# One preparation pipeline in another order: the second picture's prelude and the running sums at chunk 7

## The chip, the core and the metric

The kernel runs on one core of one Trainium2 chip. The core has five engines that work side by side and meet only through semaphores: PE (TensorE, matrix products), DVE (VectorE), ACT (ScalarE, activation functions), POOL (GpSimd) and SP (SyncE, which here only issues DMAs). Each engine takes its instructions strictly in the order in which they were written. The metric is the device time of one execution in microseconds (us); the comparison is between the medians of repeated runs.

## What is computed

Eight pictures (128 channels, 32 x 32 = 1024 tokens each) go through three layers. The reference, cut to what matters:

```python
x = x + attention(group_norm(x))            # 1x1 projections, softmax over 1024 tokens
t = to_tokens(x)                            # (8, 1024, 128)
t = t + mamba(layer_norm(t))                # below
t = t + moe(layer_norm(t))                  # 8 experts, the best 2 of each token
...
def mamba(x):
    zxbcdt = rmsnorm(x) @ W_in.T            # z 256 | xBC 320 | dt 8
    xBC = silu(causal_conv4(xBC) + conv_b)  # 4 taps over time
    dt = softplus(dt + dt_bias)             # step size of each of 8 heads
    dA = exp(dt * -exp(A_log))
    state = state * dA + (dt * x) B         # a scan over 1024 tokens
    y = C state + Dp * x
    return x + rmsnorm(y * silu(z)) @ W_out.T
```

## The kernel before

**Stages.** Three loops over the eight pictures follow each other: attention (up to 294 us in the profile), the state-space scans (about 340 to 700 us) and the experts (to the end). Between the first two lies a prelude that prepares pictures 0 and 1.

**A scan.** The scan of a picture is done in 8 chunks `c` of 128 tokens; `n = 8 b + c` counts the chunks of all pictures. For a chunk PE makes the decay exponents (`decay`, line 919, for chunk n + 2), ACT their exponentials (`decays`, line 1341, tile `dcy`), DVE multiplies by the inner products (`mixed`, line 1805), PE makes the chunk's output (`output_rows`, lines 948 to 960), DVE gates it (line 1865, tile `y_w`), and the normalisation and output product follow two and three chunks later (`mean_square` line 1822, POOL's root line 570, `output` line 1832, `out_product` line 969).

**Preparation beside the scan.** While picture b is scanned, the input of pictures b + 1 and b + 2 is prepared in small parts. Each engine has a table (`pe_parts`, `act_parts`, `dve_parts`, `pool_parts`) of entries (part, arguments, how many pictures ahead, slot). `pieces(b, slot)` is called at slots c - 0.25, c and c + 0.5 and issues the parts with that slot there; for b = 0 `slot_of` adds one to every slot, at most 7.5. So these tables alone fix where a part stands in its engine's order. The parts that matter here, in order of dependence:

- `group(g)` on PE makes the xBC channels of group g (0 and 1: x, 2: B and C); `tap(g)` on ACT (line 1272) copies them with the last tap; `conv(g, k)` on DVE (line 1713) adds tap k = 1, 2, 3, each 1021 to 1023 columns long. In group 2 they have 64 rows, in the others 128.
- `steps` (PE lines 843 and 844, ACT line 1278, DVE lines 1724 to 1728) and `softplus` (ACT lines 1308 and 1310, DVE lines 1735 to 1743) make the step sizes `dts` and `dec_a`.
- `cumulate` (PE, lines 881 to 883) makes running sums of `dec_a`; it waits for `softplus` and for `conv(1, 3)`. `exponents` (DVE, lines 1753 to 1757) copies the sums out and releases ACT's `factors` (lines 1325 and 1328) and, by SP, the DMAs of the rows.
- `gates(k)` (PE, lines 794 to 796 on `w_zh`) makes z. By `gate_order` its half g = 0 is first from picture 2 on; it writes the banks that `factors` reads, so it waits for `factors` (`m_row_factors_ready`). The half g = 1 waits for `conv(2, 3)`.
- `silus` (ACT, lines 1284 to 1296): a table load, silu of the three groups (group 2 after `conv(2, 3)`), silu of the two halves of z, a table load back.

ACT's order at the change of pictures is `decays` of chunk 1', `factors`, `decays` of chunk 2', `silus`, `decays` of chunk 3' (a prime marks the next picture). PE's is `decay` of 2', `gates` first half, the rest of chunk 0', `gates` second half.

**Prelude.** It is written out by hand behind `attended(...)` on each engine. `second_front` places picture 1's last convolutions into the first two chunks.

## Time and profile before

| | us |
|---|---|
| median of 3 runs | 957.86 (954.06 to 958.05) |
| the profiled execution | 954.08 |
| its span, first to last instruction | 952.3 |
| attention, up to | 294 |
| prelude and first scan, 294 to 393 | 99 |
| the scan from 484.98 to 529.30 | 44.32 |

All durations come from the profiled execution, which lies at the low end of the runs. A row of the timeline gives start, length, engine, line and tiles, and in brackets how long the engine stood idle ahead of it and who released it.

### The profile page before, as it was taken

To read this page: it belongs to the slowest core of one execution; us is meant where nothing else is said; L and a number is where in the kernel's file an instruction comes from. 1 tells how busy PE (TensorE), PEld (TensorE's weight loads), DVE (VectorE), ACT (ScalarE), POOL (GpSimd) and SP (SyncE) were. 2 spreads that over 40 slices of the span, in tenths; PEclk is the share of its full clock that TensorE was granted. 3 is DMA by queue.
4 is the path that set the end of the run, shared out by engine and by line. 5 is a ranking of instruction groups with operands and counts; after the bars stand their busy time and mean duration, and the time that the engine had idled before them with its cause. 6 is when DMAs were issued, how large, how long until landed. Compare 5 with 4: busy or idle time off the path is not lost.

```text
span 952.3 us, 18728 instructions
## 1 busy us (share of the span) xinstructions
PE 858.4 (90%) x7086; PEld 670.9 (70%) x7086; DVE 724.0 (76%) x1959; ACT 503.3 (53%) x740; POOL 290.8 (31%) x264
## 2 busy tenths in 40 slices
PE   3788999999998869898989899899789999999997
PEld 2555556656665758686868777776578898888887
DVE  2867677678767686868687787977968889888885
ACT  1524455455557457566575757464335544555453
POOL 0026110110010236354545454647530333033300
PEclk9979999999999879899999999999899999999999
DMA  5641011011100303213030303041000000000001
GB/s 150 192 143 23 1 23 23 1 23 23 23 1 0 77 4 74 48 31 71 8 76 3 78 1 78 1 96 50 2 1 1 24 23 24 1 23 23 24 2 44
DMA packets 30888, 36.07 MB, mean 38 GB/s; under 512 B 4560, under 2 KB 24912, under 8 KB 30800
## 3 DMA queue, kind: packets, MB, share of 16 engines
q1 hardware_dynamic: 29648, 30.68, 13.2%
q10 hardware_dynamic: 1152, 4.19, 1.2%
q8 instruction: 57, 0.93, 0.4%
q14 instruction: 31, 0.25, 0.1%
HBM read 21.50 MB, written 4.98 MB: 28 GB/s over the span
## 4 chain that ended last, share of the span: by engine, by line
PE 58%; DVE 27%; ACT 7%; issue 5%; POOL 2%; SPq 0%; DMA 0%; DVEq 0%; POOLq 0%; ACTq 0%
PE ps L1047 7%; PE ps L715 6%; DVE cacc L1713 5%; DVE acc L1997 5%; PE ps L702 4%; PE ps L794 3%; PE ps L969 3%; PE ps L796 3%; PE ps L669 3%; PE ps L795 3%; PE ps L674 2%; PE ps L691 2%; PE ps L905 2%; PE ps L684 2%; PE ps L919 2%
## 5 line engine op out<-in xcount | busy, mean ns | idle before, releaser
L1997 DVE SCALAR_TENSOR_TENSOR acc<-ps,comb,acc 128x128 f32<-128x128 f32 x512 | 139.8, 343 | 16.2 <-PE ps L1047 15.6
L1400 ACT ACTIVATE hid<-ps,b_f 128x512 f32<-128x512 f32 x128 | 87.2, 687 | 112.2 <-PE ps L796 112.1
L1047 PEld LDWEIGHTS ps<-w_f,hid 128*128 128x128 f32 x1024 | 130.6, 191 | 19.5 <-ACT hid L1400 8.0
L1047 PE MATMUL ps<-w_f,hid 128*128 128x128 f32 x1024 | 136.8, 277 | 5.0 <-ACT hid L1400 4.5
L1570 DVE TENSOR_REDUCE nmax<-ps 128x1 f32<-128x1024 f32 x64 | 78.1, 1220 | 29.7 <-PE ps L674 29.4
L1713 DVE SCALAR_TENSOR_TENSOR cacc<-ps,cw,cacc 128x1023 f32<-128x1023 f32 (+5 forms) x72 | 91.8, 1275 | 9.4 <-ACT cacc L1272 7.7
L1341 ACT ACTIVATE dcy<-ps 128x1024 f32<-128x1024 f32 x64 | 65.2, 1018 | 62.4 <-PE ps L919 62.3
L570 POOL TENSOR_TENSOR srs<-sve,neg_half 128x1 f32<-128x1 f32 x64 | 58.4, 912 | 117.7 <-DVE gram L1822 117.6
L1187 ACT ACTIVATE probs<-ps,nmax 128x1024 f32<-128x1024 f32 x64 | 71.3, 1113 | 39.2 <-DVE nmax L1570 36.5
L1805 DVE SCALAR_TENSOR_TENSOR dcy<-dcy,g_sb 128x1024 f32<-128x1024 f32 x64 | 85.4, 1334 | 0.3
L702 PEld LDWEIGHTS ps<-id_f,probs 128*128 128x128 f32 x512 | 59.0, 142 | 33.0 <-issue 23.3
L1193 ACT ACTIVATE pt<-ps 128x512 f32<-128x512 f32 x64 | 38.1, 595 | 75.4 <-PE ps L702 74.9
L702 PE MATMUL ps<-id_f,probs 128*128 128x128 f32 x512 | 68.8, 277 | 8.8 <-ACT pt L1193 6.7
L518 POOL TENSOR_TENSOR rs<-bve,neg_half 128x16 f32<-128x16 f32 x8 | 23.2, 2903 | 166.0 <-DVE bve L1618 166.0
L969 PE MATMUL ps<-y_w 128*128 128x256 f32 x256 | 69.4, 395 | 4.9 <-DVE X L1832 4.3
L1575 DVE COPY pt<-ps 128x512 f32<-128x512 f32 x64 | 43.8, 685 | 27.3 <-PE ps L702 27.0
L715 PE MATMUL ps<-pt,v_f 128*64 128x512 f32 x256 | 63.8, 613 | 0.0
L1865 DVE TENSOR_TENSOR y_w<-ps,zs 128x256 f32<-128x256 f32 x64 | 26.9, 420 | 47.8 <-PE ps L960 43.5
L794 PE MATMUL ps<-uh,w_h 128*128 128x512 f32 x128 | 61.1, 478 | 0.0
L1272 ACT ACTIVATE cacc<-ps,cb,cw 128x1024 f32<-128x1024 f32 x24 | 28.9, 1205 | 56.8 <-PE ps L796 56.8
L969 PEld LDWEIGHTS ps<-y_w 128*128 128x128 f32 x256 | 48.2, 194 | 15.2 <-DVE X L1832 5.3
L531 POOL TENSOR_TENSOR xdt<-xs,dts 128x256 f32<-128x256 f32 x64 | 54.0, 848 | 15.6 <-PE ps L960 15.6
(214 smaller groups left out, 1865.3 us busy)
## 6 DMA issues: line engine op xcount, KB each, us to landing
c_dec<-exp_dram SPq DMA_DIRECT2D x32, 256.0 KB, 5.4
xc<-in_x SPq DMA_DIRECT2D x8, 512.0 KB, 3.6
q_b<-q_a SPq DMA_DIRECT2D x16, 256.0 KB, 2.8
X<-in_x_tok ACTq DMA_DIRECT2D x8, 512.0 KB, 5.3
c_rep<-cacc SPq DMA_DIRECT2D x32, 128.0 KB, 4.6
out<-o_ch SPq DMA_DIRECT2D x8, 512.0 KB, 2.6
w_f<-in_w SPq DMA_DIRECT2D x2, 512.0 KB, 4.1
cst_f<-in_sel_rows SPq DMA_DIRECT2D x1, 512.0 KB, 4.4
```

The costliest lines, as they stand in the source:

```text
L702: last = nc.tensor.transpose(T[:, h, k * P:(k + 1) * P], probs[:, j % 2, (4 * h + k) * P:(4 * h + k + 1) * P], id_f[:])
L715: last = nc.tensor.matmul(O[e * DV:(e + 1) * DV, h, :], v_f[u][:, k, :], pt[:, k, h * BANK:(h + 1) * BANK], start=(quarter == 0), stop=(qu ...
L794: nc.tensor.matmul(o, lhs[0], rhs[0], start=True, stop=False)
L969: last = nc.tensor.matmul(ps[:, 6 + n % 2, DI:BANK].rearrange("p (k t) -> p k t", k=2), y_w[:, g, k, :], y_w[:, g, k:5:4 - k, :], start=(g ...
L1047: last = nc.tensor.matmul(ps[:, Y_BANKS[n], t * P:(t + 1) * P], hid[n % 2][:, t * P:(t + 1) * P], w2_f[:, e, :], start=True, stop=True)
L1187: nc.scalar.activation(probs[:, j % 2, :].rearrange("p (a n) -> p a n", a=2), S[j % 2], ACT.Exp, bias=nmax[:, j:j + 1], accum_out=rsum[u][ ...
L1341: nc.scalar.activation(dcy[n % 3][:].rearrange("p (a h) t -> p a (h t)", a=2), ps[:, 4:6, :], ACT.Exp).then_inc(m_decay_ready, 1)
L1400: nc.scalar.activation(hid[n % 2][:], ps[:, 4 + n % 2, :], ACT.Gelu, bias=b1_f[:, n // 2:n // 2 + 1]).then_inc(e_hidden_ready, 1)
L1570: nc.vector.tensor_reduce(nmax[:, j:j + 1], S[j % 2], AX_XY, ALU.max, negate=True).then_inc(max_ready, 1)
L1713: ins = nc.vector.scalar_tensor_tensor(cacc[b % 3][0:rows, g, k:N], banks[:, 0:N - k], cw[0:rows, g, DCONV - 1 - k:DCONV - k], cacc[b % 3] ...
L1805: nc.vector.scalar_tensor_tensor(mix[n % 3][:], dcy[n % 3][:], 1.0, g_sb[u][:, c:c + 1, :].to_broadcast([P, NH, P]), ALU.min, ALU.mult).th ...
L1997: done = nc.vector.scalar_tensor_tensor(acc[u][:, tt, :], ps[:, bank, t * P:(t + 1) * P], comb[u][:, tt, e:e + 1], acc[u][:, tt, :], ALU.m ...
```

## The change

It moves instructions and changes no arithmetic: every engine has the same instructions before and after.

```diff
         def gate_order(b):
-            return (1, 0) if b < 2 else (0, 1)
+            return (1, 0) if b < 1 else (0, 1)
...
PE, in attention's last picture, and in the prelude
+                    if j == 6 and last:
+                        steps(0, 0)
...
-            steps(0, 0)
             for h in range(2):
                 group(0, 0, 1, h)
...
-            steps(1, 1)
             inner_products(0, 0)
             for h in range(2):
                 group(1, 1, 0, h)
+            steps(1, 1)
...
PE, scan
-                    if n == 1:
-                        cumulate(1, 1)
...
                         increments(b, u)
+                    if n == 0:
+                        cumulate(1, 1)
...
-                        (group, (1, 1), 2, 4.5), (group, (2, 0), 2, 5.5), (group, (2, 1), 2, 5.5), (cumulate, (), 2, 6.5)]
+                        (group, (1, 1), 2, 4.5), (group, (2, 0), 2, 5.5), (group, (2, 1), 2, 5.5), (cumulate, (), 2, 7)]
...
ACT, scan and prelude
-                    if first and c == 1:
+                    if first and c == 0:
                         factors(1, 1)
...
-                         (shortcut, (4, NT), 1, 5.5), (factors, (), 2, 7)]
+                         (shortcut, (4, NT), 1, 5.5), (factors, (), 2, 7.5)]
...
+            tap(1, 1, 0)
             steps(1, 1)
-            tap(1, 1, 0)
             act.wait_ge(attention_done, 1)
             decays(0)
-            softplus(1, 1)
             tap(1, 1, 1)
             tap(1, 1, 2)
+            decays(1)
+            softplus(1, 1)
             shortcut(0, 0)
-            decays(1)
...
DVE, scan and prelude
-            dve_parts = [("conv", (2, 2), 1, -0.25), ("conv", (2, 3), 1, 0), ("ends", (), 1, 1), ("low", (), 2, 2.75),
+            dve_parts = [("conv", (2, 3), 1, -0.25), ("ends", (), 1, 1), ("low", (), 2, 2.75),
...
-                         ("steps", (), 2, 4.5), ("conv", (1, 1), 2, 5), ("conv", (1, 2), 2, 5),
-                         ("softplus", (0,), 2, 5.5), ("softplus", (1,), 2, 5.5), ("conv", (1, 3), 2, 6),
-                         ("exponents", (), 2, 7), ("conv", (2, 1), 2, 7)]
+                         ("steps", (), 2, 4.5), ("conv", (1, 1), 2, 5), ("conv", (1, 2), 2, 5), ("conv", (1, 3), 2, 5),
+                         ("softplus", (0,), 2, 5.5), ("softplus", (1,), 2, 5.5), ("conv", (2, 1), 2, 6),
+                         ("conv", (2, 2), 2, 7), ("exponents", (), 2, 7.5)]
...
-                for k, at in enumerate((-0.25, 0, 0, 0.5, 0.75, 0.75)):
+                for k, at in enumerate((-0.5, 0, 0, 0.5, 0.75, 1)):
...
-                    if n == 1:
-                        fronts[1]["exponents"]()
...
+                    if n == 0:
+                        fronts[1]["exponents"]()
...
             fronts[1]["low"]()
-            fronts[1]["steps"]()
             fronts[0]["inner"]()
             for k in range(1, DCONV):
                 fronts[1]["conv"](0, k)
             mixed(0)
+            fronts[1]["steps"]()
+            second_front(-0.5)
             fronts[1]["softplus"](0)
             fronts[1]["softplus"](1)
```

**DVE where one scan ends and the next begins** (here scan 2 and scan 3; the piece repeats at each change of pictures from the second on). `ein`, `cth` and `ctl` are `exponents`; `cacc 64x1023`, `64x1022` and `64x1021` are taps 1, 2 and 3 of group 2; `y_w` and `gram` close chunk 7 and then chunk 0'; `dcy` is `mixed` of chunk 1'. Before:

```order
L1753 COPY ein<-ps 128x64 [waits m_rows_read,m_cumulated]
L1754 CAST cth<-ps 64x128
L1755 TENSOR_TENSOR ctl<-ps,cth 64x128 [waits m_dve_step]
L1757 TENSOR_TENSOR ein<-ps,ein 128x64
L1713 SCALAR_TENSOR_TENSOR cacc<-ps,cw,cacc 64x1023 [waits m_tap_ready]
L1865 TENSOR_TENSOR y_w<-ps,zs 128x2x128 [waits m_z_ready,m_y_product,m_dve_step]
L1822 SCALAR_TENSOR_TENSOR gram,sve<-ps,id_mean 128x128 [waits m_rms_ready]
L1713 SCALAR_TENSOR_TENSOR cacc<-ps,cw,cacc 64x1022
L1805 SCALAR_TENSOR_TENSOR dcy<-dcy,g_sb 128x1024 [waits m_decay_ready,m_dve_step]
L1832 SCALAR_TENSOR_TENSOR X<-ps,srs,X 128x128 [waits m_rms_ready]
L1713 SCALAR_TENSOR_TENSOR cacc<-ps,cw,cacc 64x1021
```

Now:

```order
L1714 SCALAR_TENSOR_TENSOR cacc<-ps,cw,cacc 64x1022
L1864 TENSOR_TENSOR y_w<-ps,zs 128x2x128 [waits m_z_ready,m_y_product,m_dve_step]
L1823 SCALAR_TENSOR_TENSOR gram,sve<-ps,id_mean 128x128 [waits m_rms_ready]
L1754 COPY ein<-ps 128x64 [waits m_rows_read,m_cumulated]
L1755 CAST cth<-ps 64x128
L1756 TENSOR_TENSOR ctl<-ps,cth 64x128 [waits m_dve_step]
L1758 TENSOR_TENSOR ein<-ps,ein 128x64
L1714 SCALAR_TENSOR_TENSOR cacc<-ps,cw,cacc 64x1021
L1806 SCALAR_TENSOR_TENSOR dcy<-dcy,g_sb 128x1024 [waits m_decay_ready]
L1833 SCALAR_TENSOR_TENSOR X<-ps,srs,X 128x128 [waits m_rms_ready]
L1864 TENSOR_TENSOR y_w<-ps,zs 128x2x128 [waits m_z_ready,m_y_product]
```

`exponents` stood ahead of taps 1 and 2 of group 2; it now stands behind both and behind `y_w` and `gram` of chunk 7 as well. Tap 3 of group 2 stood behind `mixed` of chunk 1' and stands ahead of it now.

**PE at the same place.** L881 to L883 (now L883 to L885) are `cumulate`; L919 is `decay`, L969 `out_product`, and `w_zh` is the first half of `gates`. Before:

```order
L881 MATMUL ps<-dec_a,tri_f 128x64
L882 MATMUL ps<-dec_a,ones_f 128x64
L883 MATMUL ps<-tri_f,dec_a 64x128
L919 MATMUL ps<-rhs_c,lhs_c 128x512 x2
L969 MATMUL ps<-y_w 128x256 x2
L948 MATMUL ps<-cacc,d_diag 128x128 x2
L953 MATMUL ps<-c_dec,state 32x128 x8
L960 MATMUL ps<-dcy,xdt 32x128 x8
L919 MATMUL ps<-rhs_c,lhs_c 128x512 x2
L794 MATMUL ps<-xh,w_zh 128x512
```

Now:

```order
L921 MATMUL ps<-rhs_c,lhs_c 128x512 x2
L883 MATMUL ps<-dec_a,tri_f 128x64
L884 MATMUL ps<-dec_a,ones_f 128x64
L885 MATMUL ps<-tri_f,dec_a 64x128
L971 MATMUL ps<-y_w 128x256 x2
L950 MATMUL ps<-cacc,d_diag 128x128 x2
L955 MATMUL ps<-c_dec,state 32x128 x8
L962 MATMUL ps<-dcy,xdt 32x128 x8
L921 MATMUL ps<-rhs_c,lhs_c 128x512 x2
L796 MATMUL ps<-xh,w_zh 128x512
```

`cumulate` has moved behind `decay` of chunk 1'. `gates` stands where it stood, behind `decay` of chunk 2' and ahead of chunk 0'.

**DVE in the prelude**, from `xl` of picture 1 on; `dtr` and `dta` are `steps`, `g_sb` is `inner` of picture 0, `dcy` is `mixed` of chunk 0. Before:

```order
L1704 TENSOR_TENSOR xl<-ps,xh 128x1024 [waits m_xh_ready]
L1724 TENSOR_TENSOR dtr<-dtp 128x64 [waits m_dt_copied]
L1725 TENSOR_TENSOR dtr<-dtr,dtb 128x64 [waits m_dve_step]
L1728 SCALAR_TENSOR_TENSOR dta<-dtr 128x64 [waits m_dve_step]
L1770 TENSOR_TENSOR g_sb<-ps,tri_f 128x1024 [waits m_inner_product]
L1713 SCALAR_TENSOR_TENSOR cacc<-ps,cw,cacc 128x1023 [waits m_tap_ready,m_inner_ready]
L1713 SCALAR_TENSOR_TENSOR cacc<-ps,cw,cacc 128x1022 [waits m_dve_step]
L1713 SCALAR_TENSOR_TENSOR cacc<-ps,cw,cacc 128x1021 [waits m_dve_step]
L1805 SCALAR_TENSOR_TENSOR dcy<-dcy,g_sb 128x1024 [waits m_decay_ready]
L1735 TENSOR_SCALAR dtw<-dte 128x64 [waits m_softplus_step]
```

Now:

```order
L1705 TENSOR_TENSOR xl<-ps,xh 128x1024 [waits m_xh_ready]
L1771 TENSOR_TENSOR g_sb<-ps,tri_f 128x1024 [waits m_inner_product]
L1714 SCALAR_TENSOR_TENSOR cacc<-ps,cw,cacc 128x1023 [waits m_tap_ready,m_inner_ready]
L1714 SCALAR_TENSOR_TENSOR cacc<-ps,cw,cacc 128x1022 [waits m_dve_step]
L1714 SCALAR_TENSOR_TENSOR cacc<-ps,cw,cacc 128x1021 [waits m_dve_step]
L1806 SCALAR_TENSOR_TENSOR dcy<-dcy,g_sb 128x1024 [waits m_decay_ready]
L1725 TENSOR_TENSOR dtr<-dtp 128x64 [waits m_dt_copied]
L1726 TENSOR_TENSOR dtr<-dtr,dtb 128x64 [waits m_dve_step]
L1729 SCALAR_TENSOR_TENSOR dta<-dtr 128x64 [waits m_dve_step]
L1714 SCALAR_TENSOR_TENSOR cacc<-ps,cw,cacc 128x1023 [waits m_tap_ready]
```

The three step-size instructions went from ahead of `inner` and group 0's convolutions to behind `mixed`, with the first tap of group 1 between them and `softplus`. On PE the sixteen products of `steps` went likewise from ahead of `inner_products` to behind group 0.

## Rows read from the trace of the kernel before

**Rows 1.** The page's part 4: chain that ended last, shares by engine
```profile
PE 58%; DVE 27%; ACT 7%; issue 5%; POOL 2%; SPq 0%; DMA 0%; DVEq 0%; POOLq 0%; ACTq 0%
```
**Rows 2.** Two scan periods: us, busy (and instructions) of PE, PEld, DVE, ACT, POOL, granted clock, DMA
```profile
437.66:484.98 47.32, 44.00 (x477) 35.18 (x477) 35.52 (x69) 29.25 (x43) 22.71 (x23) 0.93 0.21 40
484.98:529.30 44.32, 40.94 (x477) 33.26 (x477) 35.50 (x69) 29.26 (x43) 22.71 (x23) 1.00 0.20 42
```
**Rows 3.** The waits: engine, line, who released it, us in total, times, longest
```profile
PE ps L881 <- DVE cacc L1713: 12.5, 6, 2.1
```
**Rows 4.** DVE's timeline, scan 2 to 3: start, length, line, tiles
```profile
486.87 0.20 DVE L1757 TENSOR_TENSOR ein<-ps,ein 128x64 f32<-128x64 f32 x1
487.00 1.26 DVE L1713 SCALAR_TENSOR_TENSOR cacc<-ps,cw,cacc 64x1023 f32<-64x1023 f32 x1
...
488.85 1.27 DVE L1713 SCALAR_TENSOR_TENSOR cacc<-ps,cw,cacc 64x1022 f32<-64x1022 f32 x1
490.15 1.65 DVE L1805 SCALAR_TENSOR_TENSOR dcy<-dcy,g_sb 128x1024 f32<-128x1024 f32 x1
...
491.98 1.26 DVE L1713 SCALAR_TENSOR_TENSOR cacc<-ps,cw,cacc 64x1021 f32<-64x1021 f32 x1
```
**Rows 5.** PE's timeline at the same place
```profile
483.99 0.41 PE L881 MATMUL ps<-dec_a,tri_f 128*128 128x64 f32 x2 [2.12 <-DVE cacc L1713]
...
488.04 0.73 PE L919 MATMUL ps<-rhs_c,lhs_c 128*128 128x512 f32 x2
488.61 0.40 PE L794 MATMUL ps<-xh,w_zh 128*128 128x512 f32 x1
...
494.58 0.39 PE L796 MATMUL ps<-xh,w_zl 128*128 128x512 f32 x1
...
498.54 0.73 PE L919 MATMUL ps<-rhs_c,lhs_c 128*128 128x512 f32 x2 [0.63 <-ACT dcy L1341]
```
**Rows 6.** ACT's timeline at the same place
```profile
487.27 0.25 ACT L1328 ACTIVATE expc<-ps 64x128 f32<-64x128 f32 x1
488.81 1.03 ACT L1341 ACTIVATE dcy<-ps 128x1024 f32<-128x1024 f32 x1 [1.28 <-PE ps L919]
489.85 1.28 ACT L1284 ACT_TABLE_LOAD   x1
...
494.24 1.91 ACT L1295 ACTIVATE zs<-ps 128x1024 f32<-128x1024 f32 x2
...
497.46 1.02 ACT L1341 ACTIVATE dcy<-ps 128x1024 f32<-128x1024 f32 x1
```
**Rows 7.** PE, scan 0 to 1: first gates matmul, last gates matmul, granted clock 0.59 between
```profile
394.72 0.77 PE L794 MATMUL ps<-xh,w_zh 128*128 128x512 f32 x1 [0.83 <-ACT expc L1328]
...
403.09 0.39 PE L796 MATMUL ps<-xh,w_zl 128*128 128x512 f32 x1
...
396.00:402.00 6.00, 6.00 (x85) 4.91 (x85) 3.96 (x8) 4.76 (x5) 0.11 (x1) 0.59 0.29 75
```
**Rows 8.** The prelude: PE and, with L1193, L1341, ACT
```profile
295.96 1.07 PE L702 MATMUL ps<-id_f,probs 128*128 128x128 f32 x8 [2.10 <-ACT pt L1193]
298.78 0.59 ACT L1193 ACTIVATE pt<-ps 128x512 f32<-128x512 f32 x1
301.50 3.83 PE L715 MATMUL ps<-pt,v_f 128*64 128x512 f32 x16
325.16 0.28 PE L843 MATMUL ps<-w_dt,xh 128*128 128x16 f32 x1 [2.45 <-DVE xl L1704]
328.13 3.78 PE L905 MATMUL ps<-c_rep,cacc 32*128 32x128 f32 x16
362.09 1.02 ACT L1341 ACTIVATE dcy<-ps 128x1024 f32<-128x1024 f32 x1
```
**Rows 9.** One line of DVE over the span: min, median, max ns; first and last start
```profile
L1725 DVE TENSOR_TENSOR dtr<-dtr,dtb x8: 224/224/2112, 299.8 to 606.6; 128x64 f32<-128x64 f32 x8
```
**Rows 10.** PE's timeline: the same inner products in a scan
```profile
504.52 2.05 PE L905 MATMUL ps<-c_rep,cacc 32*128 32x128 f32 x16
```

## The prediction

> **What bounds the kernel now.** I read the chain that ended last first: PE carries 58% of it, DVE 27%, ACT 7% [rows 1]. So PE sets the pace on the whole, but DVE is late somewhere, and the waits say where: PE's `cumulate` stands idle behind a DVE convolution six times, 12.5 us in all [rows 3], once at each change of pictures in the scans. The table of two scan periods says what else can cost there: they hold the same 477 PE instructions, but one takes 47.32 us at a mean granted clock of 0.93 and the next 44.32 at 1.00 [rows 2]. Then I read one change of pictures engine by engine (scan 2 to 3), because the change turns around just these rows. There DVE works without a pause from the first convolution of group 1 to 493 us; PE waits 2.12 us for it at 483.99 [rows 5]; ACT waits for PE, loads its table at 489.85, and from there its `silus` end in the second table load and the decays at 497.46 [rows 6], for which PE waits 0.63 at 498.54 [rows 5]. So the end of ACT's `silus` sets when the next scan goes on, and a delay of it moves everything behind it by as much.
>
> **The change, part one: the six changes of pictures.** Each engine keeps its instructions; only the order counts.
>
> DVE now runs tap 1 of group 2, `y_w`, `gram` and tap 2 ahead of `exponents`. In the rows these four fill the time from 487.00 to 490.15, 3.15 us [rows 4]. DVE has no pause there that could take them up (tap 3 of group 1, which `exponents` followed before too, only moves ahead of `softplus`), so `exponents` ends at 487.07 + 3.15 = 490.2. ACT's `factors` ended at 487.52, 0.45 behind [rows 6]; now 490.65. Two things hang on it. ACT's decays of chunk 2' stand behind `factors` on ACT: they started at 488.81 and now start at 490.6, 1.8 later, and the table load and all of `silus` with them. PE's first half of `gates` waits for `factors` too: 488.61 becomes 490.7, 2.1 later [rows 5]. Behind it on PE's queue stand all of chunk 0' and the second half of `gates`, for which ACT's last silu waits.
>
> What the change gives at the same place: tap 3 of group 2 ends at about 490.2 + 1.26 = 491.5 and not 493.24 [rows 4], but ACT, 1.8 later itself, only reaches its silu at about 495, so this gains nothing. PE's wait of 2.12 us ahead of `cumulate` goes, wholly or in part, but PE then only waits longer in front of `gates`. It finished decay 2' at 488.77 [rows 5]; with all of the 2.12 gained it would be 486.65. Its new wait is therefore between 1.9 us (nothing gained) and 4.0 (all gained); I take 3.3, nearer to the second, since `cumulate` no longer waits for a convolution. The row factors' DMAs start 3.15 later on SP; they feed the scan after next, some 40 us on, so I cost them at nothing; the c_rep spread queued behind them is held by the same `silus`. Sum: 1.8 us at each of six changes, 10.8. For the first of them (scan 0 to 1), whose slots differ, this is an estimate from the others.
>
> The new wait has a second price. Before, the 2.1 us waits at this place cost the clock once in the five changes from scan 1 on [rows 2]: the period with 0.93. At the first change, where PE waits twice (0.83 shown), the clock fell to its lower level, 1.2 GHz, and first to last product of `gates` took 403.48 - 394.72 = 8.76 us [rows 7], against 494.97 - 488.61 = 6.36 at full clock [rows 5]: 2.4 us, and 3.0 by the two periods [rows 2]. I take 2.5 for each. PE's wait of 2.45 us in the prelude was followed by half speed as well: the inner products behind it took 3.78 us [rows 8] and take 2.05 in a scan [rows 10]. A wait of 3.3 should therefore lose the clock more often than not; I take four of five changes where before had one: 3 x 2.5 = 7.5, with 0 (none more, one less: -2.5) and 10 (all five) as ends. The Trainium skill, TensorE: Matmul & The Clock Gate, section "HAM oscillation — how this bites in real kernels", says that idle stretches between bursts re-throttle PE each time they recur; the one loss in five says that this is not certain at 2.1 us.
>
> **Part two: the prelude.** `steps(0, 0)` goes into the 2.10 us in which PE waits ahead of the last transposes at 295.96 [rows 8]. Its sixteen products take at most the 2.97 us of the same step of picture 1 (325.16 to 328.13, mostly at half speed [rows 8]); at full speed they fit. Group 1 then follows those transposes at once, and what is late next is ACT's last `pt` copy, done at 299.37; the value products start there and not at 301.50: 2.1 us gained [rows 8]. `steps(1, 1)` leaves its place ahead of the inner products, 328.13 - 325.16 = 2.97 us. So the path to group 0's tap and DVE's convolutions is 2.97 shorter; it comes back ahead of `decay(0)`, which waits for the copy of `steps`, but there DVE is busy with those convolutions. Making `exponents` and the first `gates` of picture 1 ready earlier helps only as far as `conv(2, 3)` allows, with which `silus` ends. I take 2.1 + 3.0 = 5.1, and 0.4 for the rest: 5.5 gained by the decays at 362.09 [rows 8]. Ends: 2.1 (only the attention end counts) and 9.8, when the inner products also regain full clock (1.7) and DVE's convolutions meet no wait at all (an estimate of 3).
>
> DVE's moved step sizes are small, 0.22 us each, but once one took 2.11 [rows 9], in the prelude, while POOL multiplied c_dec. The Trainium skill, SBUF — State Buffer, section "Who interferes with whom", says that a DVE instruction with two SBUF inputs and a POOL instruction that reads SBUF exclude each other for the whole instruction. By it they would be blocked again, now beside POOL's xw products, and two such blocks would leave 5.5 - 3.8 = 1.7 us; the row agrees with the rule, but my sum keeps 5.5.
>
> **The sum** on the profiled execution: 954.1 + 10.8 + 7.5 - 5.5 = 966.9. That execution lies 3.8 us under the median of 957.86. I do not add this: the slower runs are likely to have lost the clock at further changes, which the 7.5 already counts.
>
> **Rivals.**
> - *The clock holds.* The delay comes, but PE's idle falls so that no change from scan 1 on loses the clock, and the one loss before (2.5) goes: 954.1 + 10.8 - 2.5 - 5.5 = 956.9, no change. For it: four waits of 2.1 us cost nothing. Against: the new wait is half as long again.
> - *The prelude outweighs the scans.* Its upper end of 9.8, and a held clock: 954.1 + 8.3 - 9.8 = 952.6, and lower with each loss that the prelude is spared. It decides from the point where the prelude gains more than the scans' 8.3. For it: PE ran at half speed behind 325.16 [rows 8, 10]. Against: picture 1's convolutions are still a DVE chain of nine taps.
> - *The order does what PE's waits suggest.* If `factors` were in time, the 12.5 us of [rows 3] would be gained and the prelude's 5.5: 936. Against: `exponents` stands behind 3.15 us of DVE work in a stretch where DVE never pauses.
>
> **How the numbers follow.** Forecast 0.60 (own range 960 to 975), held clock 0.27, prelude outweighs 0.09, waits gained 0.04. About 0.5% (4.8 us) is what a measurement of this kernel can tell from no change; so slower means over 962.6 and faster under 953.1. Of the forecast nearly all is slower; of the held clock a tenth too; of the prelude rival some two thirds are faster: slower 0.62, same 0.28, faster 0.10. The range takes in the forecast's and the held clock's: 955 to 975.
>
> **What would show it.** Right: PE's L881 rows no longer behind a convolution; in their stead a wait of about 3 us on ACT's expc ahead of `gates` at five or six changes; the periods at 46 us where the clock is 1.00 and near 48.5 where it is not; the first silu table load of scan 3 some 1.8 later against its `decay`; the value products 2 us earlier in the prelude. Wrong: periods of 44.3 or less, or a prelude (294 to the first scan's second table load) shortened by more than 10 us.

## The result, and the profile after

The changed kernel takes 967.57 us (966.77 to 968.1) against 956.75 us (954.06 to 958.05) of the kernel before on the same chip: a ratio of 1.0116, interval 1.009 to 1.0142. It is slower, by 10.8 us. The profiled execution took 966.77 us, its span is 965.0 (before 952.3), so the trace has to account for 12.7 us.

PE's waits show the exchange at once. The first view is the list of PE's waits in the changed kernel (engine, tile and line, whom it waited for; us in all, times, longest). The line numbers of PE are two higher than before, those of DVE and ACT one (that of `y_w` is one lower).

```profile
PE ps L796 <- ACT expc L1329: 21.3, 7, 4.2
PE ps L883 <- DVE cacc L1714: 4.4, 1, 4.4
```

The six waits of `cumulate` for a convolution [rows 3] are gone; the one left, of 4.4 us, stands in scan 0, where the second picture's sums now are. PE waits longer than before, now ahead of `gates` for ACT's `factors`. At the change from scan 2 to 3 the three engines read so; first PE (start, length, engine, line, tiles, idle ahead and releaser):

```profile
483.70 0.73 PE L921 MATMUL ps<-rhs_c,lhs_c 128*128 128x512 f32 x2
487.79 0.47 PE L796 MATMUL ps<-xh,w_zh 128*128 128x512 f32 x1 [3.35 <-ACT expc L1329]
488.79 0.58 PE L797 MATMUL ps<-xl,w_zh 128*128 128x512 f32 x1
489.60 1.91 PE L971 MATMUL ps<-y_w 128*128 128x256 f32 x4
```

then DVE,

```profile
484.49 1.26 DVE L1714 SCALAR_TENSOR_TENSOR cacc<-ps,cw,cacc 64x1022 f32<-64x1022 f32 x1
485.79 0.42 DVE L1864 TENSOR_TENSOR y_w<-ps,zs 128x256 f32<-128x256 f32 x1
486.34 0.22 DVE L1754 COPY ein<-ps 128x64 f32<-128x64 f32 x1
486.99 0.20 DVE L1758 TENSOR_TENSOR ein<-ps,ein 128x64 f32<-128x64 f32 x1
```

and ACT:

```profile
487.23 0.26 ACT L1326 ACTIVATE eo<-ein 128x64 f32<-128x64 f32 x1 [5.82 <-DVE ein L1758]
487.55 1.00 ACT L1342 ACTIVATE dcy<-ps 128x1024 f32<-128x1024 f32 x1
488.57 1.28 ACT L1285 ACT_TABLE_LOAD   x1
495.35 1.02 ACT L1296 ACTIVATE zs<-ps 128x1024 f32<-128x1024 f32 x1 [1.63 <-PE ps L798]
496.39 1.28 ACT L1297 ACT_TABLE_LOAD   x1
```

PE had finished decay 2' at 484.4 and stood until 487.79, because DVE ran tap 2, `y_w` and `gram` ahead of `exponents` (`ein`), and ACT's `factors` (`eo`, `expc`) came behind that. A microsecond into `gates` the products become slower (0.58 and 0.63 instead of 0.39, `out_product` 1.91 instead of 1.02): the clock fell to its lower level (the granted clock was 0.50 from 490 to 492). Then ACT's last silu waits 1.63 us for PE.

The scan periods, which were 44.32 us with one of 47.32 [rows 2], are now, cut at PE's decays (duration, busy time of the engines with counts, granted clock, DMA):

```profile
432.04:479.61 47.57, 42.55 (x476) 34.45 (x476) 35.29 (x69) 29.14 (x43) 23.28 (x22) 0.96 0.20 39
479.61:527.15 47.54, 42.52 (x477) 34.41 (x477) 35.29 (x69) 29.14 (x43) 23.29 (x22) 0.96 0.18 39
574.71:622.17 47.46, 42.47 (x476) 34.16 (x476) 35.29 (x69) 29.13 (x43) 23.30 (x22) 0.96 0.19 40
```

In the third the clock held behind the wait for `factors` and fell elsewhere, at 608.

**Where the 12.7 us lie.** I cut every trace at the same four events: PE's first group product of picture 0 (the end of attention), ACT's second table load of `silus` in the first scan, the same load at the sixth change of pictures, and ACT's table load for the experts. The stretches, in us:

| kernel | attention | prelude | six changes | last scans | rest | span | median |
|---|---|---|---|---|---|---|---|
| before | 291.35 | 69.44 | 268.34 | 70.62 | 252.55 | 952.3 | 956.75 |
| after | 289.36 | 66.93 | 283.51 | 72.36 | 252.84 | 965.0 | 967.57 |
| difference | -2.0 | -2.5 | +15.2 | +1.7 | +0.3 | +12.7 | |

Attention is the same program in both; that stretch lay between 289.3 and 293.0 in the runs below. Its 2.0 us go with the clock: from 84 to 86 us the granted clock was 0.50 in the kernel before and 1.00 in the changed one, and over all the traces the stretch is some 2.0 us longer where the clock fell there, and some 1.3 longer where it fell near 20 us. So the prelude gained 2.5 us and the scans lost 16.9.

### The profile page after: what moved, and what is told of

It reads as the page before. It is cut to its first block, busy times and chain, and to the rows that moved or that the text cites. A ratio compares the mean times of both kernels' runs of the same rounds, so it can differ in the third digit from the quotient of the medians.

```text
span 965.0 us, 18723 instructions
## 1 busy us (share of the span) xinstructions
PE 862.1 (89%) x7086; PEld 674.0 (70%) x7086; DVE 721.0 (75%) x1959; ACT 502.4 (52%) x740; POOL 293.8 (30%) x264
## 4 chain that ended last, share of the span: by engine, by line
PE 60%; DVE 25%; ACT 6%; issue 5%; POOL 3%; SPq 0%; DMA 0%; DVEq 0%; ACTq 0%; POOLq 0%
PE ps L1049 7%; PE ps L715 6%; DVE acc L1998 5%; PE ps L796 4%; PE ps L798 4%; PE ps L702 4%; PE ps L797 4%; DVE cacc L1714 3%; PE ps L971 3%; PE ps L669 3%; PE ps L674 2%; PE ps L691 2%; PE ps L907 2%; PE ps L725 2%; PE ps L950 2%
## 5 line engine op out<-in xcount | busy, mean ns | idle before, releaser
L971 PE MATMUL ps<-y_w 128*128 128x256 f32 x256 | 73.5, 413 | 3.7 <-DVE X L1833 3.1
L531 POOL TENSOR_TENSOR xdt<-xs,dts 128x256 f32<-128x256 f32 x64 | 57.0, 895 | 13.0 <-PE ps L962 13.0
L971 PEld LDWEIGHTS ps<-y_w 128*128 128x128 f32 x256 | 49.9, 203 | 15.2 <-DVE X L1833 5.0
```

What stands on the lines that cost most here:

```text
L971: last = nc.tensor.matmul(ps[:, 6 + n % 2, DI:BANK].rearrange("p (k t) -> p k t", k=2), y_w[:, g, k, :], y_w[:, g, k:5:4 - k, :], start=(g ...
```

## Experiments

Each was timed beside the kernel before, whose median was 955.2 to 958.1 from one comparison to the next; the ratios have their intervals.

### The two halves by themselves

The changed prelude, with the sums of the second picture in scan 0, and the old three tables:

```diff
 (changed kernel, with the tables of the kernel before)
-                         (group, (1, 1), 2, 4.5), (group, (2, 0), 2, 5.5), (group, (2, 1), 2, 5.5), (cumulate, (), 2, 7)]
+                         (group, (1, 1), 2, 4.5), (group, (2, 0), 2, 5.5), (group, (2, 1), 2, 5.5), (cumulate, (), 2, 6.5)]
...
```

> The changed prelude (with the second picture's sums in scan 0) in front of the old order of the scans. Theory, from the trace of the changed kernel: the prelude gains 2.5 us (1.55 at the value products, 1.0 behind them), so about 955 against 957.5 of the kernel before. Rival one, the term of the prediction: 5.5 us, so about 952. Rival two: the prelude gains nothing and the 2.5 us lay in the run; then 957.5. In the trace: the decays of the first scan's second table load against the first group product of picture 0 are 66.4 us apart (before 72.4 less what the prelude gains).

949.08 us, ratio 0.9911 (0.9897 to 0.9925): 8.5 us faster than before, more than every theory said. And the old prelude with the new tables:

> The old prelude with the three changed tables of the scans alone. Theory: each of the six changes of pictures costs 2.1 us of wait on the factors and 1.1 us of lost clock, some of the first more: 16 to 19 us, so 973 to 976. Rival (the clock price is hidden or comes from the prelude's new phase): 10.8 us, the delay alone, so 968. In the trace: a wait of 3.3 us on ACT's expc ahead of the gates at five changes, and periods of 47.5 us.

971.67 us, ratio 1.0149 (1.0134 to 1.0164): 14.1 slower. The halves sum to +5.7, both together make +10.8. The stretches of the traces:

| kernel | attention | prelude | six changes | last scans | rest | span |
|---|---|---|---|---|---|---|
| prelude alone | 290.69 | 66.34 | 265.83 | 70.64 | 252.80 | 946.3 |
| scans alone | 292.91 | 69.46 | 280.88 | 72.36 | 253.19 | 968.8 |

In place, the prelude is worth 3.1 us alone and 2.5 with the new tables. The further 2.5 that it gains in the scans alone is clock: its six changes hold one fall less than those of before, and the fall at the first change is shorter (391 to 395 us, where that of before lasted from 394 to 401). With the new tables nearly every change loses the clock whatever the prelude does, so that part is not to be had. The rest of the 8.5 against the trace's 6.0 is that the profiled execution of the kernel before, at 954.08, lies 3.5 us under its median here, and that of this run 1.0 under its own. Where the clock fell in the others, no record tells.

### Exponents back to an early place

One part of the change taken back: the sums of chunk 7 at 6.5, `exponents` ahead of the mix and of tap 2, `factors` at 7. The convolutions stay where the change put them.

```diff
-                         ("conv", (2, 2), 2, 7), ("exponents", (), 2, 7.5)]
+                         ("exponents", (), 2, 6.75), ("conv", (2, 2), 2, 7)]
...
-(cumulate, (), 2, 7)]
+(cumulate, (), 2, 6.5)]
...
-(factors, (), 2, 7.5)]
+(factors, (), 2, 7)]
```

> The changed kernel with one part taken back: exponents at 6.75, ahead of the mix of chunk 0' and of tap 2 of group 2, the cumulated sums at 6.5 and ACT's factors at 7; the convolutions stay where the change put them. Theory (the late exponents hold PE and ACT): the wait ahead of the gates goes at six changes, and with it 2.1 us of delay and 1.1 us of clock at each: 19 us, to 946 to 950. Rival: it is the moved convolutions that hold the silus, so the wait on expc goes but PE waits for the silus in its stead, and the time stays at 963 to 968.

962.27 us, ratio 1.0048 (1.003 to 1.0066). Neither theory: the wait on `factors` is gone, and yet the periods are 47.9 us. A third engine had taken the place. POOL, then PE in this run:

```profile
488.50 1.47 POOL L570 TENSOR_TENSOR srs<-sve,neg_half 128x1 f32<-128x1 f32 x1 [3.47 <-DVE gram L1823]
489.95 1.84 POOL L531 TENSOR_TENSOR xdt<-xs,dts 128x256 f32<-128x256 f32 x2
```

```profile
491.36 1.08 PE L962 MATMUL ps<-dcy,xdt 128*32 128x128 f32 x16 [2.62 <-POOL xdt L531]
```

PE now comes to chunk 0' earlier and needs POOL's `xdt`; that stands on POOL's queue behind the root of `gram`, and DVE's `gram` stands behind tap 2. The clock has its part in the 47.9 us too: it fell twice in each of these periods, behind this wait (granted 0.50 from 492 to 494) and once without a wait (0.50 from 468 to 470). So tap 2 was put behind `gram` (7 becomes 7.5):

```diff
-                         ("exponents", (), 2, 6.75), ("conv", (2, 2), 2, 7)]
+                         ("exponents", (), 2, 6.75), ("conv", (2, 2), 2, 7.5)]
```

> The changed kernel with exponents at 6.75, the sums at 6.5 and the factors at 7, as in the run with early exponents, and tap 2 of group 2 behind y_w and gram (7.5) instead of ahead of them. Theory: the run with early exponents was held by DVE's gram of chunk 5', which stood behind tap 2, then by POOL's step for the root and its xdt of chunk 0', for which PE waited 2.6 us at each change (14.8 us in seven waits). With the tap behind gram that wait falls under 0.5 us, the periods from 47.9 to 44.0 to 44.5, and the time by six times 3.5, to 940 to 943. Rival: POOL is late for another reason, the wait stays at 2 us or more and the time at 958 to 963.

950.49 us, ratio 0.9911 (0.9886 to 0.9936). The waits for `xdt` fall from 14.8 us in seven to 2.2 in three, and the periods are

```profile
446.48:490.67 44.19, 40.88 (x478) 33.16 (x477) 34.92 (x68) 29.27 (x44) 20.41 (x22) 1.00 0.20 42
490.67:534.83 44.16, 40.85 (x478) 33.16 (x477) 34.92 (x68) 29.27 (x43) 20.42 (x22) 1.00 0.20 42
```

The theory holds for the mechanism and for three of the five periods; in the two others (45.7 and 45.3 between second table loads) the clock fell once. The time is 7 to 10 us over the forecast: besides these falls, the first change had nothing to give (42.97 before the tap moved, 42.87 after), and the last scans took 3.2 us back (73.86 against 70.65), with a longer stretch at the lower clock. This kernel beats both; so does the prelude alone, by as much. Early `exponents` with tap 2 behind `gram` thus take some 17 us off the changed kernel (967.57 to 950.49), and the `cumulate` without its wait brings 0.1 us a period (44.2 against 44.32).

### What the clock costs, by itself

In the changed kernel, products that no result uses in PE's wait ahead of `gates`. They stand at all six changes (the expectation says five).

```diff
                     if g == 0:
+                        if b >= 2:
+                            pe.wait_ge(m_out_added, NT * (b - 1) - 3)
+                            for i in range(12):
+                                nc.tensor.matmul(ps[:, 6, :], w_zh[:, 0:P], xh[:, 0:BANK], start=True, stop=True)
                         pe.wait_ge(m_rows_ready, b + 1)
```

> The changed kernel with twelve more products of 128x512 (0.23 us each at full clock, 2.8 in all) into a bank that nobody reads, in PE's wait of 3.35 us ahead of the gates, at the five changes from scan 1 on; no result uses them. Theory: the half speed behind the wait costs 1.1 us at each change, so with PE busy the gates take 6.4 us from first to last instead of 7.5, and the time falls by 5 to 6 us, to 962. Rival one: PE's clock behind the wait costs nothing on the path (ACT's silus are the later ones anyway): 967, unchanged. Rival two: the added products run into the gates or into the weight loads and cost: 968 to 972.

958.85 us, ratio 1.0017 to the kernel before (1.0002 to 1.0032): 8.7 us less than the changed kernel, for more work on PE, and more than the theory's 5 to 6. In the traces the six changes take 274.06 us and not 283.51. The added products and the first of `gates`, then one period, and the stretches that answer to the rows after `gates`:

```profile
483.75 3.05 PE L858 MATMUL ps<-xh,w_zh 128*128 128x512 f32 x12 [0.19 <-DVE X L1837]
486.91 0.47 PE L796 MATMUL ps<-xh,w_zh 128*128 128x512 f32 x1
```

```profile
447.94:493.88 45.94, 43.97 (x490) 35.41 (x489) 35.30 (x68) 29.16 (x44) 23.31 (x22) 1.00 0.24 46
488.00:490.00 2.00, 2.00 (x19) 1.69 (x21) 1.09 (x2) 1.99 (x3) 1.30 (x1) 1.00 0.18 49
490.00:492.00 2.00, 2.00 (x76) 1.77 (x69) 1.36 (x4) 2.00 (x4) 0.80 (x2) 1.00 0.39 117
```

So a period of the changed kernel has three parts: 44.32 as before, 1.6 of plain delay (45.94), and 1.6 of clock (47.55). The changed kernel itself shows the 45.95 where its clock held (second table loads at 543.90 and 589.85), so the added products did not make it. That settles both prices at a change.

Which engine carries the delay of 1.6? In the filled kernel PE's gates end at 492.8 and ACT's second silu of them starts at 492.8 too. To tell, `factors` was put behind ACT's decays of chunk 2' in the filled kernel:

```diff
-                    if first and c == 0:
-                        factors(1, 1)
+                    if c == 0 and b + 1 < B:
+                        factors(b + 1, 1 - u)
...
-                         (shortcut, (4, NT), 1, 5.5), (factors, (), 2, 7.5)]
+                         (shortcut, (4, NT), 1, 5.5)]
```

> The kernel with the filled wait, and ACT's factors behind the decays of chunk 2' instead of ahead of them, so that ACT's table load and silus can start 1.0 us earlier at each change of pictures while PE's gates still wait for the factors. Theory: with the clock held, the two ends of the delay lie within 0.1 us of each other (PE's second half of the gates ends at 492.8, ACT's second silu of them starts at 492.85 in the trace of the filled wait), so freeing ACT alone gives nothing: ACT then waits about 1 us for the gates, the periods stay at 45.9 and the time at 958 to 959.5. Rival, the prediction's own reading (ACT's chain sets the delay): periods of 44.9 and six times 1.0 less, 953.

958.73 us against 958.85, the periods 45.9 as before. ACT's table load comes earlier, and its last silu waits for PE instead:

```profile
485.93 1.28 ACT L1289 ACT_TABLE_LOAD   x1
491.97 1.02 ACT L1300 ACTIVATE zs<-ps 128x1024 f32<-128x1024 f32 x1 [0.89 <-PE ps L798]
```

PE's `gates` start where they did (38.95 us behind the second table load of the change before, against 38.97), so the move did not delay PE. Both engines are late by the same amount, and freeing ACT alone gives nothing; PE alone was not freed.

### The prelude in pieces

`steps(0, 0)` alone, in the kernel before:

```diff
+                    if j == 6 and last:
+                        steps(0, 0)
...
-            steps(0, 0)
             for h in range(2):
                 group(0, 0, 1, h)
```

> The kernel before with steps(0, 0) alone moved into PE's wait ahead of the last transposes. Theory: 1.8 us from the first group product of picture 0 to the value products (before 15.5 us apart), and nothing behind them: about 955.7 against 957.5. Rival: the step sizes come earlier, and with them DVE and ACT behind them, so that the gain grows behind the value products to 3 us or more: 954.5.

951.26 us, ratio 0.993 (0.9914 to 0.9946). The value products start 8.08 us behind the first group product, against 10.15: the 2.1 us of the prediction. But the whole prelude is 68.16, only 1.3 shorter: the clock, which fell at 299 before, held there and fell at 312 instead. The rest of the gain lies in the first and third change (42.55 and 44.30 against 43.77 and 45.84), in clock again. So the median agrees with neither theory.

Everything else of the prelude, without that move:

> All of the changed prelude and of the second picture's sums but for steps(0, 0), which stays where it was, with the old tables of the scans. The changed prelude alone gave 8.5 us by medians. Theory: this part gives what steps(0, 0) does not, 6 to 7 us, part of it as clock that later changes of pictures keep: 951. Rival: the gain is that of steps(0, 0) and a lucky clock, and this run gives 2 us or less: 955 or more.

953.28 us, ratio 0.9948 (0.9928 to 0.9969): prelude 68.18, first change 41.47. Near the middle of the two theories. The medians of such pieces do not add: 6.9 us for `steps(0, 0)` and 4.9 for this make 11.7, and both together gave 8.5. In the traces the prelude is 1.3 us shorter with either and 3.1 with both.

The sums of the second picture alone, with their exponentials, factors, order of gates and a later slot of its last convolution:

```diff
-            return (1, 0) if b < 2 else (0, 1)
+            return (1, 0) if b < 1 else (0, 1)
...
-                    if n == 1:
-                        cumulate(1, 1)
...
+                    if n == 0:
+                        cumulate(1, 1)
```

> The kernel before with the second picture's sums, exponentials and factors in scan 0 moved from chunk 1 into chunk 0 and the halves of its gates in the other order, with its last convolutions half a slot apart; the prelude as before. Theory: it shortens the first change of pictures (43.8 us from one second table load to the next) by 1 to 2 us and nothing else: 956. Rival one: the convolutions of picture 1 are not earlier without the moved prelude, so the sums only wait: 957.5 or more. Rival two: it holds most of the gain of the changed prelude: 951.

954.8 us, ratio 0.9965 (0.9947 to 0.9983), but the profiled execution took 958 and lost the clock early in the prelude (its value products began 12.05 us behind the first group product), so its stretches can't be set beside the others; its first change is 43.91, unchanged. What this piece is worth stays open.

`steps(1, 1)` put back in the changed prelude:

```diff
+            steps(1, 1)
             inner_products(0, 0)
             for h in range(2):
                 group(1, 1, 0, h)
-            steps(1, 1)
...
+            fronts[1]["steps"]()
             fronts[0]["inner"]()
...
-            fronts[1]["steps"]()
```

> The changed prelude with the old tables of the scans, and steps(1, 1) put back: PE's products ahead of the inner products, ACT's copy ahead of the tap, DVE's three step-size instructions ahead of the inner-product mask. Theory, from the trace: the move shortened PE's path to picture 1's first tap by 4 us, but put DVE's step sizes into the chain of picture 1's convolutions (2.2 us with the block beside POOL, and 1.9 us of waits on ACT), so that it is worth 0 to 1 us in all; this run then has 66.3 to 67.5 us from the first group product to the first scan's second table load, as the changed prelude has (66.3), and 949 to 950.5 us. Rival, the term of the prediction: the move is worth 3 us, and this run has 69 us there and takes 952.

951.85 us, ratio 0.9954 (0.9932 to 0.9977), with single runs from 946.7 to 955.7. The interval lies just clear of that of the prelude alone (0.9897 to 0.9925): by the medians the move is worth 2.8 us and by the ratios 4.1, near the rival's 3. The trace shows none of it: 66.54 us of prelude against 66.34, and 265.72 of changes against 265.83. But that trace is of the fastest execution; the nine that took 949 us or more had a lower mean clock (0.959 to 0.970, against 0.975), and where they lost it is not on record. So the move gives 0.2 us on the path that the traces show, and whether the rest of what the medians say is clock stays open. DVE with the step sizes late (the prelude alone) and early (put back):

```profile
329.77 3.92 DVE L1714 SCALAR_TENSOR_TENSOR cacc<-ps,cw,cacc 128x1023 f32<-128x1023 f32 x3 [2.95 <-ACT cacc L1273]
334.43 1.93 DVE L1806 SCALAR_TENSOR_TENSOR dcy<-dcy,g_sb 128x1024 f32<-128x1024 f32 x1 [0.75 <-ACT dcy L1342]
340.40 0.20 DVE L1736 TENSOR_SCALAR dtw<-dte 128x64 f32<-128x64 f32 x1 [2.00 <-ACT dtl L1311]
343.58 2.59 DVE L1714 SCALAR_TENSOR_TENSOR cacc<-ps,cw,cacc 128x1022 f32<-128x1022 f32 x2
```

```profile
324.83 0.26 DVE L1725 TENSOR_TENSOR dtr<-dtp 128x64 f32<-128x64 f32 x1 [3.60 <-ACT dtp L1279]
325.58 2.11 DVE L1729 SCALAR_TENSOR_TENSOR dta<-dtr 128x64 f32<-128x64 f32 x1
332.41 3.92 DVE L1714 SCALAR_TENSOR_TENSOR cacc<-ps,cw,cacc 128x1023 f32<-128x1023 f32 x3 [2.96 <-ACT cacc L1273]
341.87 2.59 DVE L1714 SCALAR_TENSOR_TENSOR cacc<-ps,cw,cacc 128x1022 f32<-128x1022 f32 x2
```

Counted from the first group product (290.69 and 289.27), picture 1's first convolutions start at 39.1 with the move and at 43.1 without it, 4.1 us earlier; the last two of group 1 start at 52.9 and 52.6. All of it is given back on the way: DVE waits 0.75 for the decays and 2.00 for ACT's `softplus`, and does the step sizes in between. Ahead of the move they lay where DVE stood idle 3.60 us anyway.

Last, the clock of the prelude, again with products that no result uses, ahead of the inner products and ahead of the second picture's sums:

> The changed prelude with the old tables of the scans, and products of 128x256 that no result uses in two of PE's waits, 14 in the 2.1 us ahead of the inner products and 16 behind the second decays' copy in the 4.4 us ahead of the second picture's sums. Theory: half speed behind these waits costs 2 to 3 us of the prelude (inner products 3.3 us against 2.05 at full clock, gates 0.7 us late), so the stretch from the first group product to the second table load falls from 66.3 to 64 and the time to 946 or 947. Rival: DVE's convolutions and ACT's copies are later than PE there, so the clock costs nothing on the path: 66 us and 949.

949.63 us, ratio 0.9921 (0.9894 to 0.9948): no gain over 949.08. The first filling held the clock (the inner products took 2.05 us and not 3.17), and the prelude took 64.13 us and not 66.34. Only 0.8 to 0.9 us of that is the filling: in this execution the clock had also held behind the early `steps(0, 0)`, and three traces in which it held there without any filling have 64.9 to 65.1 (next section). The second filling came too late, behind 4.17 us of wait. And the six changes took 270.13 instead of 265.83, because the clock fell in places where it had held, among them

```profile
374.00:376.00 2.00, 2.00 (x9) 1.73 (x9) 1.93 (x3) 2.00 (x6) 1.02 (x1) 0.62 0.00 0
418.00:420.00 2.00, 2.00 (x11) 1.79 (x11) 1.93 (x3) 2.00 (x5) 0.92 (x1) 0.71 0.01 4
466.00:468.00 2.00, 2.00 (x9) 1.63 (x8) 1.96 (x2) 2.00 (x6) 0.26 (x1) 0.66 0.00 0
```

## Why the prediction came out right

The forecast of 966.9 stands beside a median of 967.57, and its mechanism is what the trace shows. But it is a sum in which errors cancelled: the scans came out 1.4 us under it, the prelude 3.0 over it, and attention gave 2.0 us of clock that no term had. The sum also stands on the profiled execution of 954.08: against the median of 956.75 the change is 10.8 us, and the terms make 12.8.

**The delay, 1.8 us at each change.** Right in kind, 1.6 in size (45.94 against 44.32). At the first change, an estimate in the prediction, delay and clock together made 1.2 (44.94 against 43.77). The prediction took ACT's 1.8 as the term and PE's 2.1 as another view of it; the run with the decays first shows that the two end together. The new wait was put at 3.3 between 1.9 and 4.0 and measured 3.35. The wait for `cumulate` was gained in full and lost again ahead of `gates`, as the prediction said.

**The clock, four of five changes.** The count was right. From scan 1 on the clock fell at four of the five changes; at the remaining one, at 583 and with the same wait, it held:

```profile
582.88 0.47 PE L796 MATMUL ps<-xh,w_zh 128*128 128x512 f32 x1 [3.34 <-ACT expc L1329]
630.34 0.76 PE L796 MATMUL ps<-xh,w_zh 128*128 128x512 f32 x1 [3.34 <-ACT expc L1329]
```

The price was wrong: 2.5 forecast, 1.6 measured at three of them; only where it fell inside the wait (630.34, where the first product already takes 0.76) was it 2.5 (8.68 us from ACT's first table load to its second, against 6.18). The step that failed is the reading of [rows 2]: the period of 47.32 us was taken as one fall for 3.0 us. (The other source of the 2.5, the first change, holds a fall that lasts from 394 to 401 us, nearly twice as long as these.) In windows of two microseconds that period holds two:

```profile
436.00:438.00 2.00, 1.33 (x8) 1.08 (x9) 2.00 (x5) 0.00 (x0) 1.69 (x2) 1.00 0.00 0
438.00:440.00 2.00, 2.00 (x8) 1.67 (x7) 1.52 (x7) 1.24 (x3) 0.60 (x1) 0.61 0.00 0
440.00:442.00 2.00, 2.00 (x32) 1.34 (x34) 0.94 (x1) 0.20 (x2) 0.00 (x0) 0.54 0.14 33
466.00:468.00 2.00, 2.00 (x20) 1.85 (x19) 1.36 (x3) 1.53 (x3) 2.00 (x3) 1.00 0.00 0
468.00:470.00 2.00, 2.00 (x12) 1.77 (x12) 1.93 (x3) 2.00 (x5) 1.16 (x1) 0.79 0.00 0
470.00:472.00 2.00, 2.00 (x24) 1.35 (x27) 1.01 (x1) 0.64 (x2) 0.00 (x0) 0.50 0.00 0
```

Each costs 1.5. The first follows the wait for `cumulate`, as the prediction's one in five; the second, at 468, follows no wait. The changed kernel has such a fall too, at 608. From the second change on the clock cost 5.9 us net: 8.9 after (the five stretches between second table loads less 45.93 each: 1.66, 1.64, 1.58, 0.02 and 4.02, the last with the falls at 608 and 630) less 3.0 before. The last scans, where no term stood, cost 1.7 more. Those 1.7 us appear in all kernels with the late `exponents`, and the traces place them. Counted from the sixth change's second table load, DVE's instructions stand within 0.2 us of those of before up to 64.5 us; its next `y_w` comes 1.73 us late. There, just ahead of that `y_w`, the changed kernel has a fall:

```profile
704.00:706.00 2.00, 2.00 (x22) 1.60 (x20) 0.35 (x1) 0.00 (x0) 0.26 (x1) 0.50 0.00 0
```

The kernel before has its last falls at 674 and 687, where they cost next to nothing. So the clock cost 7.6 us, against the 7.5 forecast, by luck.

What the Trainium skill says in TensorE: Matmul & The Clock Gate, section "HAM oscillation — how this bites in real kernels", that recurring idle stretches re-throttle PE, agrees here in the main: four of five waits of 3.35 us lost the clock, the fifth did not, and none of the six filled ones did.

**The prelude, 5.5 us.** Mis-sized: 2.5 in the changed kernel, 3.1 alone. Part of the gap is clock. The sixteen products of `steps(0, 0)` filled PE's wait to 0.41 us, but in both these traces the clock fell behind it all the same; the changed kernel:

```profile
293.97 1.66 PE L702 MATMUL ps<-id_f,probs 128*128 128x128 f32 x8 [0.41 <-ACT pt L1194]
295.85 0.63 PE L797 MATMUL ps<-xl,w_xh 128*128 128x512 f32 x1
```

So group 1 ran at half speed, and the value products waited for it instead of for ACT. With early exponents, the late tap and the filled wait, runs whose instructions are the same up to the end of this stretch, the clock held there, and the prelude took 65.05, 65.02 and 64.88 us: 4.4 to 4.6 gained. `steps(0, 0)` was priced at 2.1 and gave 1.6 where the clock fell and 2.1 where it held, as it did by itself. The term of 3.0 for `steps(1, 1)` is the one that failed: on the path that the traces show it is worth 0.2, and what the medians say beyond that is open. The prediction followed PE's path, saw that the copy comes back ahead of `decay(0)`, and counted on DVE being busy then; it did not count DVE's own step sizes, which moved out of an idle stretch into the chain of picture 1's nine taps, with ACT's `softplus` behind them. In the changed kernel the chain reads

```profile
333.28 1.55 DVE L1806 SCALAR_TENSOR_TENSOR dcy<-dcy,g_sb 128x1024 f32<-128x1024 f32 x1 [0.75 <-ACT dcy L1342]
334.75 1.50 DVE L1725 TENSOR_TENSOR dtr<-dtp 128x64 f32<-128x64 f32 x1
339.09 0.20 DVE L1736 TENSOR_SCALAR dtw<-dte 128x64 f32<-128x64 f32 x1 [1.12 <-ACT dtl L1311]
```

The addition that takes 0.22 us elsewhere took 1.50 here, from 334.75 to 336.25, beside POOL's `xw` that ended at 336.17. That is the block that the prediction named with the Trainium skill's SBUF — State Buffer, section "Who interferes with whom", and then left out of its sum. It came once, and not in the prelude alone, where the mix ahead of it took it (1.93 us against 1.2). The kernel before had two such blocks in a row, 2.11 and 2.01 us from 329.16 on beside POOL's product for `c_dec`, of which the prediction saw one.

**The rivals.** The clock did not hold; with it held by force the time is 958.85, near the 956.9 that this rival gave. The prelude did not outweigh the scans, but alone it would have been faster by 8.5 us (6.0 by the spans of the traces), more than the forecast's 5.5. PE's waits could not be gained: even with `exponents` in time the scan period stays at 44.2, so of the 12.5 us of [rows 3] only 0.1 a period came back.

## What to carry to other kernels

A small instruction that releases two other engines sets more than its own length: behind 3 us of longer work it cost 1.6 us of delay at each change from the second on and as much again of clock at most of them, on both engines at once. When a step is moved, follow its parts on every engine, since what is shortened on one can land in the chain of another. And before a mean clock is priced, cut the stretch small enough to count the falls in it.

## What was not expected of the hardware

- The clock fell in stretches where PE's rows show no wait. At 468 of the kernel before PE is busy 2.00 of 2.00 us in the windows on both sides; what it had just done were the sixteen step products of 16 columns (0.26 us each) with eight transposes of 32x32 and a decay between them. The changed kernel has a fall in the same place of a later scan (608), and the run with early exponents in five (from 467 to 471 for one).
- Equal waits do not have equal ends: behind two waits of 3.34 us the clock held once (583) and was already down at the first product once (630).
- A wait filled with large products held the clock (twelve of 128x512 in 3.05 us, six of six changes), one filled with products of 16 columns held it in some executions and not in others. In the changed kernel half speed lasted to 297.9, and in three traces with the same instructions the clock held. Of the nine traces with the early `steps(0, 0)`, it held in the five whose clock had fallen at 84 us in attention and fell in the four whose clock had not; why, the runs do not tell.
- A clock kept in one place was lost in another: with the prelude's first wait filled, the prelude was 2.2 us shorter (0.8 to 0.9 of them by the filling) and the changes 4.3 longer. Why the falls came there, the runs do not tell.
